# Turning half of the probability units of long tiles by a DMA exchange and VectorE squares of 32

### What does this kernel compute?

```python
def attn(q, w_qkv, w_dense):            # q: 1 x 1024 x 512; 32 query heads, 8 key/value heads, head size 128
    qkv = q @ w_qkv.T
    ...
    scores = jnp.einsum('bskgd,btkd->bkgst', qh, kh) * scale
    scores = jnp.where(causal, scores, jnp.finfo(scores.dtype).min)
    probs = jax.nn.softmax(scores, axis=-1)
    attn = jnp.einsum('bkgst,btkd->bskgd', probs, vh)
    return attn.reshape(Bq, Sq, NHEADS * HEAD_D) @ w_dense.T

x = x + _layernorm(attn(_layernorm(x), w_qkv, w_dense))
x = x + _layernorm(ffn(_layernorm(x)))  # quantised silu(x w1) * (x w3), then w2; inner size 1792
```

### What was edited?

Units 3 and 2 of the long tiles t = 3, 5, ..., 55 (27 tiles) are no longer turned on TensorE. Their scores are computed with the key columns permuted in quarters (rhs read in runs of 32 keys), for unit 2 with all keys of the last block, with a mask of its own. After normalising, the row goes to DRAM in one transfer and comes back in four with partition quarters exchanged; VectorE transposes squares of 32, ScalarE copies the hi part and VectorE makes the lo part from SBUF. The turned units of short tiles get a pair of buffers of their own (pT_short). The list of items is now built for pairs of steps: the scores of the swapped units are computed ahead, and each engine takes its items of the pairs in an order shifted by a table of offsets of its own.

```diff
+    SWAPPED = range(3, T - NT, 2)
+    SWAPS = (3, 2)
+
+    def swapped(t, u):
+        return t in SWAPPED and u in SWAPS
...
+    def pair_items(t):
+
+        g, s, last = t // NT, t % NT, TILES[t]
+        turns = [("P", t + 1, 0, h) for h in range(HG)]
+        items = [("PV", t, 0), ("E", t + 2, 3), ("PV", t, 1), turns[0], ("PV", t, 2), ("E", t + 2, 2),
+                 turns[1], ("PV", t, 3), ("PV", t, 4)]
+        for j in range(5, last + 1):
+            items += [*turns[j - 3:j - 2], ("PV", t, j)]
+        items += [("O", t), *turns[max(2, last - 2):], ("S", t + 2, 0), ("S", t + 2, 1), ("RQ", t + 3), ("Y", t, 0), ("Y", t, 1),
+                  ("E", t + 2, 0), ("Y", t, 2), ("E", t + 2, 1), ("Y", t, 3), ("T", t + 2, 3), ("A", t), ("T", t + 2, 2),
+                  ("RQ", t + 4), ("H", t + 2, 3)]
+        items += [("PV", t + 1, j) for j in range(TILES[t + 1] + 1)] + [("O", t + 1), ("H", t + 2, 2)]
+        items += [("S", t + 3, 0), ("S", t + 3, 1), ("E", t + 3, 0), ("S", t + 3, 2), ("E", t + 3, 1), ("S", t + 3, 3),
+                  ("E", t + 3, 2)]
+        if s in (3, 5):
+            items += [("RKV", g + 1, s - 3), ("RKV", g + 1, s - 2), ("D", g + 1, (s - 3) // 2)]
+        far = [("S", t + 4, u) for u in SWAPS if swapped(t + 4, u)] + [None, None]
+        items += [("Y", t + 1, 0), far[0], ("E", t + 3, 3), ("P", t + 2, 0, 0), ("Y", t + 1, 1), far[1], ("P", t + 2, 0, 1),
+                  ("Y", t + 1, 2), ("P", t + 2, 1, 0), ("Y", t + 1, 3), ("P", t + 2, 1, 1), ("A", t + 1)]
+        return [item for item in items if item]
+
+    ATTENTION = [item for t in range(2) for item in step_items(t)]
+    for t in SWAPPED:
+        ATTENTION += pair_items(t - 2)
...
+    PE_MOVES = {("S", 0, 0): -12.1, ("S", 0, 2): -14.6, ("P", 1, 1, 0): -24.3, ("S", 1, 1): 13.7, ("Y", 1, 1): 8.1,
+                ("Y", 1, 2): 7, ("P", 2, 0, 0): 13.4, ("S", 2, 0): -6.5, ("S", 2, 2): -12.9, ("S", 2, 3): -37,
...
+    def in_order(moves):
+        first, end = ATTENTION.index(("PV", 1, 0)), ATTENTION.index(("O", T - NT - 1)) + 1
+        pairs = ATTENTION[first:end]
+
+        def place(k):
+            kind, *args = pairs[k]
+            name = (kind, args[1]) if kind in ("RKV", "D") else (kind, args[0] % NT, *args[1:])
+            return k + moves.get((kind,), 0) + moves.get(name, 0)
+
+        waiting = {kind: [item for item in reversed(pairs) if item[0] == kind] for kind, *_ in pairs}
+        return [*ATTENTION[:first], *(waiting[pairs[k][0]].pop() for k in sorted(range(len(pairs)), key=place)),
+                *ATTENTION[end:]]
...
     def keys_of(t, u):
-        return TILES[t] * P + SPAN * (u + 1)
+        return (TILES[t] + 1) * P if swapped(t, u) else TILES[t] * P + SPAN * (u + 1)
...
+            def swap_away(t, u):
+                e = SWAPS.index(u)
+                sp.wait_ge(p_ready, softmax_count(t, u))
+                sp.dma_start(p_scr[e, :, 0:keys_of(t, u)], whole_row(t, u)).then_inc(swap_out[e], 16)
+
+            def swap_back(t, u):
+                e, m = SWAPS.index(u), TILES[t] + 1
+                sp.wait_ge(swap_out[e], 16 * swap_count(t, u))
+                if swap_count(t, u) > 1:
+                    sp.wait_ge(swap_turned, swap_number(t - 2, u))
+                for c in range(HG):
+                    sp.dma_start(back[e][c * SPAN:(c + 1) * SPAN, 0:m * P].rearrange("q (a x) -> q a x", a=HG),
+                                 p_scr[e, :, c * SPAN * m:(c + 1) * SPAN * m].rearrange("(a q) x -> q a x", a=HG)
+                                 ).then_inc(swap_in[e], 16)
 
...
+                if t - 3 in SWAPPED:
+                    for u in SWAPS:
+                        swap_away(t - 3, u)
+                    for u in SWAPS:
+                        swap_back(t - 3, u)
...
+            def hi_of_swap(t, u):
+                act.wait_ge(swap_turned, swap_number(t, u))
+                act.wait_ge(o_full, t - 1)
+                nc.scalar.copy(pT[0][:, 0:TILES[t] + 1, u * P:(u + 1) * P], squared(t, u)).then_inc(swap_hi, 1)
...
             def masked_max(t, h):
                 dve.wait_ge(s_full, softmax_count(t, h))
-                n = keys_of(t, h)
-                nc.vector.tensor_tensor_reduce(out=whole_row(t, h)[:, 0:n],
-                                               in0=psS[:, h % 2, score_offset(n):score_offset(n) + n],
-                                               in1=mask[:, S - n:S], scale=-SCALE, scalar=-NEG,
+                n, first, keys = keys_of(t, h), score_offset(keys_of(t, h)), mask[:, S - keys_of(t, h):S]
+                if swapped(t, h):
+                    first = BANK - n // 2
+                if h in SWAPS and t - 2 in SWAPPED and p_banks(t) == 2:
+                    dve.wait_ge(swap_out[SWAPS.index(h)], 16 * swap_count(t - 2, h))
+                out, scores = whole_row(t, h)[:, 0:n], psS[:, SOFT[t, h] % 2, first:first + n]
+                if swapped(t, h) and h == 2:
+                    dve.wait_ge(const_ready, MASK_2 + 3)
+                    out, scores = (u.rearrange("p (c x) -> p c x", c=HG) for u in (out, scores))
+                    keys = mask_2[:, :, 2 * P - n // HG:2 * P]
+                nc.vector.tensor_tensor_reduce(out=out, in0=scores, in1=keys, scale=-SCALE, scalar=-NEG,
                                                op0=ALU.add, op1=ALU.min,
-                                               accum_out=negmax[:, h:h + 1]).then_inc(s_done, 1)
+                                               accum_out=negmax[:, column(t, h)]).then_inc(s_done, 1)
...
+            def turn_squares(t, u):
+                e, m = SWAPS.index(u), TILES[t] + 1
+                dve.wait_ge(swap_in[e], 16 * HG * swap_count(t, u))
+                nc.vector.transpose(square[e][:, 0:m * P].rearrange("p (k a q) -> p a k q", k=m, a=HG),
+                                    back[e][:, 0:m * P].rearrange("p (a k x) -> p a k x", a=HG, k=m)
+                                    ).then_inc(swap_turned, 1)
+
+            def lo_of_swap(t, u):
+                dve.wait_ge(swap_hi, swap_number(t, u))
+                hi, lo = [v_[:, 0:TILES[t] + 1, u * P:(u + 1) * P] for v_ in pT]
+                lo_part(lo, squared(t, u), hi).then_inc(swap_lo, 1)
 
...
+                queries = [u[:, h * P:(h + 1) * P] for u in qT[t % 3]]
+                if swapped(t, h):
+                    for c, lo in ((0, BANK - n // 2), (2, BANK)):
+                        dst = psS[:, slot, lo:lo + n // 2].rearrange("p (c k x) -> p c k x", c=2, x=SPAN)
+                        last = product(dst, [(queries, [u[:, 0:n].rearrange("p (k c x) -> p c k x", c=HG, x=SPAN)[:, c:c + 2]
+                                                        for u in kT[e]])])
+                    key = n
                 while key < n:
                     cols = max(2 * P, min(BANK - (at_ + key) % BANK, n - key))
-                    last = product(psS[:, h % 2, at_ + key:at_ + key + cols],
-                                   [([u[:, h * P:(h + 1) * P] for u in qT[t % 3]], [u[:, key:key + cols] for u in kT[e]])])
+                    last = product(psS[:, slot, at_ + key:at_ + key + cols],
...
                 if j % TPB == 0:
-                    pe.wait_ge(t_done, TURN["P", t, j // TPB, HG - 1] + 1)
-                for k, (a, b) in enumerate(split_passes([u[:, j, :] for u in v[t // NT % 2]], [u[:, j, :] for u in pT])):
+                    pe.wait_ge(t_done, TURN["P", t, j // TPB, 1 if t in SWAPPED else HG - 1] + 1)
+                if t in SWAPPED and j == 0:
+                    pe.wait_ge(swap_lo, swap_number(t, SWAPS[-1]))
+                for k, (a, b) in enumerate(split_passes([u[:, j, :] for u in v[t // NT % 2]], [u[:, j, :] for u in pT_of(t)])):
```

More of the change, by code:

```diff
@@ L80, in step_items @@
             shares = [[], [0], [1], []] if following else [[], [0, 1], [], [2]]
-        exps = [("E", t + 1, h) for h in range(HG) if following]
+        exps = [("E", t + 1, h) for h in range(HG) if following and not swapped(t + 1, h)]
         for h in range(HG):
             items.append(("P", t, 0, h))
-            if following:
+            if following and not swapped(t + 1, h):
                 items.append(("S", t + 1, h))
@@ L90, in step_items @@
             items += [("Y", t - 1, head) for head in shares[h]]
-            if h == 2 and t + 2 < T:
+            if t == 0 and h == 2:
+                items.append(("RQ", 2))
+            if t == 1 and h == 0:
+                items.append(("RQ", 3))
+            if h == 2 and T - NT <= t < T - 2:
                 items.append(("RQ", t + 2))
@@ L94, in step_items @@
                 items.append(("RKV", g + 1, (s - 4) * 2 + h // 2))
+        if t == 1:
+            return items + [("P", t, 1, 0), *exps, ("Y", t - 1, 2), ("P", t, 1, 1), ("Y", t - 1, 3), ("P", t, 1, 2),
+                            ("P", t, 1, 3), ("A", t - 1), ("S", 3, 3), ("S", 3, 2)]
         if two:
@@ L107, in step_items @@
             items.append(("zeros",))
+        if t == 0:
+            items.append(("mask",))
         if last:
```

(89 more changed lines are left out.)

2 lines of the change are left out of this document (1 added, 1 removed), and 20 rows, old and new, of tables (ACT_MOVES, DVE_MOVES, PE_MOVES).

### What does the profiler show before the change?

One profiled execution on the slowest core, in us unless ns is written; L12 is line 12 of the kernel. 1 busy time (PEld: TensorE's weight loads), 2 busy tenths in 40 slices (PEclk: granted clock), 3 DMA queues, 4 the chain that ended last, 5 costly groups with the idle time before them and its releaser, 6 DMA issues.

```text
span 1226.1 us, 18328 instructions
## 1 busy us (share of the span) xinstructions
PE 1201.5 (98%) x6188; PEld 1001.3 (82%) x6188; DVE 775.5 (63%) x1941; ACT 610.3 (50%) x1387; POOL 686.3 (56%) x806
## 2 busy tenths in 40 slices
PE   9999999999999999999999999999999899999996
PEld 7788888878888888888888888888888778888885
DVE  4554545466666666666666666666666866655668
ACT  6433242255756666666566666666658631111111
POOL 7744555333834735635545536535675667776645
PEclk9999999999999999999999999999999999999998
DMA  6444554341131231121131131221512011001101
GB/s 217 139 163 172 181 192 160 138 138 18 27 95 18 35 87 27 27 87 27 26 93 20 26 95 27 37 79 25 147 18 61 1 52 52 14 38 51 52 0 69
DMA packets 160835, 89.76 MB, mean 73 GB/s; under 512 B 137584, under 2 KB 145776, under 8 KB 157424
## 3 DMA queue, kind: packets, MB, share of 16 engines
q1 hardware_dynamic: 160752, 88.72, 25.0%
HBM read 61.43 MB, written 27.26 MB: 72 GB/s over the span
## 4 chain that ended last, share of the span: by engine, by line
PE 90%; DVE 5%; ACT 3%; DMA 1%; issue 0%; POOL 0%; SPq 0%; POOLq 0%; ACTq 0%
PE psS L1169 26%; PE psOY L1281 16%; PE psOY L1169 14%; PE psOY L1296 13%; PE psT L1169 10%; PE psT L1265 10%; DVE pT_lo L888 1%; PE psS L1317 1%; ACT pT_hi L738 1%; DVE y L1011 1%; DVE oT_lo L888 0%; ACT probs_short L743 0%; PE psS L1181 0%; ACT oT_hi L858 0%; PE psS L1175 0%
## 5 line engine op out<-in xcount | busy, mean ns | idle before, releaser
L888 DVE TENSOR_TENSOR pT_lo<-psT,pT_hi 128x512 fp32r<-128x512 f32 (+3 forms) x384 | 211.8, 553 | 76.0 <-ACT pT_hi L738 73.0
L513 POOL TENSOR_SCALAR probs_long<-probs_long,rsum 128x928 f32<-128x928 f32 (+7 forms) x124 | 115.5, 931 | 251.8 <-DVE rsum L952 251.1
L738 ACT CAST pT_hi<-psT 128x512 fp32r<-128x512 f32 (+3 forms) x384 | 182.3, 477 | 65.3 <-PE psT L1265 63.0
L1169 PE MATMUL psS<-kT_hi,qT_hi 128*128 128x256 f32 (+8 forms) x384 | 148.1, 386 | 0.0
L743 ACT ACTIVATE probs_long<-probs_long,negmax 128x928 f32<-128x928 f32 (+7 forms) x124 | 119.0, 960 | 36.1 <-DVE negmax L944 35.9
L1265 PE MATMUL psT<-ident,probs_long 128*128 128x128 f32 x812 | 131.6, 275 | 1.3 <-DVE pT_lo L888 0.2
L1265 PEld LDWEIGHTS psT<-ident,probs_long 128*128 128x128 f32 x812 | 99.0, 140 | 39.1 <-DVE pT_lo L888 22.4
L1169 PE MATMUL psS<-kT_hi,qT_lo 128*128 128x256 f32 (+8 forms) x384 | 127.6, 332 | 0.0
L1169 PE MATMUL psS<-kT_lo,qT_hi 128*128 128x256 f32 (+8 forms) x384 | 127.0, 331 | 0.0
L944 DVE CUSTOM_DVE_ANT_0 probs_long<-psS,mask 128x928 f32<-128x928 f32 (+7 forms) x124 | 120.8, 975 | 4.1 <-PE psS L1169 2.2
L1281 PE MATMUL psOY<-pT_hi,v_hi 128*128 128x512 f32 x288 | 118.2, 410 | 2.5 <-DVE pT_lo L888 2.5
(11 more groups left out here) (168 smaller groups left out, 2967.5 us busy)
## 6 DMA issues: line engine op xcount, KB each, us to landing
q_raw<-q_scr SPq DMA_DIRECT2D x256, 64.0 KB, 2.4
raw<-in_w_qk SPq DMA_DIRECT2D x10, 1024.0 KB, 5.9
q_scr<-cB SPq DMA_DIRECT2D x16, 512.0 KB, 2.6
q_scr<-cA SPq DMA_DIRECT2D x16, 512.0 KB, 2.6
raw_wd<-in_w_dense SPq DMA_DIRECT2D x8, 1024.0 KB, 7.7
raw_up<-in_w_up SPq DMA_DIRECT2D x7, 1024.0 KB, 4.9
v_scr<-vout SPq DMA_DIRECT2D x16, 256.0 KB, 2.3
kT_lo<-k_scr SPq DMA_DIRECT2D x8, 512.0 KB, 4.6
```

What stands on the lines that cost most here:

```text
L513: nc.gpsimd.tensor_scalar(row, row, rsum[:, h:h + 1], 1.0, ALU.mult, ALU.mult).then_inc(p_ready, 1)
L738: nc.scalar.copy(dst, src).then_inc(t_hi, 1)
L888: return nc.vector.tensor_tensor(dst, source, hi.bitcast(F32), ALU.subtract)
L1169: last = nc.tensor.matmul(dst, a, b, start=(start and k == 0), stop=(stop and k == len(terms) - 1), skip_group_check=resumed)
```

### How long did it take before?

| what | before |
|---|---|
| median of 3 runs | 1229.44 us (1228.57 to 1230.32) |
| the profiled execution: its own time | 1227.88 us |
| its span in the trace | 1226.1 us |
| TensorE busy, whole span | 1201.5 us (98%) |
| VectorE, ScalarE, GpSimd busy, whole span | 775.5, 610.3, 686.3 us |
| from 400 to 500 us: TensorE, VectorE, ScalarE, GpSimd | 99.7, 65.5, 63.1, 54.8 us, granted clock 1.00 |
| the same stretch: mean busy share of the DMA engines | 0.23, 48 GB/s |
| chain that ended last: TensorE's share | 90%, of it the turns of probabilities 10% |

### Did it help?

The kernel now needs 3.5% less time.

The changed kernel took 1185.74 us (median of 4 runs, 1184.06 to 1186.24), the kernel before 1229.01 us on the same footing. The ratio of the times is 0.9645, 95% interval 0.9629 to 0.9662: 43.3 us off, where 32 were forecast. The profiled execution took 1184.06 us. First the page of after: span, busy time of each engine, and the chain that ended last by engine and line.

The account below looks back on a forecast made before the run. TensorE, 99.7% busy in attention (400 to 500 us), was taken as the bound, so only work taken off it would help. Sum: 1229.4 - 38 + 1 + 5 = 1197 us, range 1186 to 1212.

Parts of the forecast that it names:

- The direction: Whole kernel: forecast to get faster, chance 0.89; within 0.2% 0.03, slower 0.08.
- 348 turns: Long tiles in attention: 128x128 transposes taken off TensorE at 110 ns each, 38 us, all on the path.
- the 1 us for 32 more key columns in one unit: TensorE scores of unit 2: three passes over the added columns, about 0.04 us per tile, 1 us in all.
- 5 us of new waits: TensorE in attention: allowance of 5 us for queues in a new fixed order with VectorE at 80%.
- this loss of short waits: TensorE in attention: fewer short waits for pT_lo, as long tiles use the two turn banks half as much; no size.
- Its opening sentence: Attention, 250 to 830 us: TensorE busy 99.7% (400 to 500 us), so only work taken off it shortens the kernel.
- strongest way to slower: Attention: chain from normalised row to low part late for each of 27 pairs; at 2 us, 1246 us; slower 0.08.
- the two tiles of look-ahead: Exchange in attention: transfers of 2.6 and 4.6 us run two tiles, some 20 us, ahead and should mostly be hidden.
- The VectorE term: Attention: VectorE gets 54 transposes over 44,500 columns, roughly 50 us, raising it from 66% to about 80% of the stretch.

### Why the prediction missed its range by 0.3 us

Forecast were 1197 us with a range of 1186 to 1212; measured were 1185.7. The direction was right, the gain of 43.3 us was put at 32. In what follows a turn is a 128x128 transpose of probabilities on TensorE; VectorE and ScalarE then cast it out of one of two PSUM banks.

**The main cause of the gain.** 348 turns left TensorE, which bounds the kernel, and they were on the path in full. The prediction priced them at 110 ns each, 38 us, from the distance between successive starts. With 348 dummy turns put back into the changed kernel, on which no engine waits, it took 1223.2 us, 37 to 39 us more: 107 to 112 ns each. This step was right, and so was the 1 us for 32 more key columns in one unit (1.4 us by the starts).

**The step that failed: 5 us of new waits on TensorE.** The prediction added them because VectorE would reach 80% of the stretch with all queues in a fixed order. VectorE did reach 79%, but the gaps on TensorE went down by 5 us. By the starts of its matmuls TensorE had 11.3 us of gaps (distances beyond the usual one) in attention before and 6.3 after; its weight loads waited for an emptied turn bank 58 times (18.5 us) before and 3 times (1.2 us) after. The prediction named this loss of short waits and gave it no number; a term of +5 should have been one of -5, and with it the sum is 1187. Its opening sentence, that only work taken off TensorE shortens the kernel, rested on a busy share of 99.7% and failed with it: one gap of 0.29 us, at 404.4 us, stands in the timeline of before where no idle time is printed. That such gaps cost time was shown in the old kernel: with the casts of units 2 and 3 of the long tiles cut short and all turns kept it took 1219.0 us, 8 to 9 less, with TensorE's work unchanged. And the changed kernel with the 348 dummy turns is still 4.5 us faster than before (2.8 to 6.3 by the interval); this is where the rest of the gain sits. How it divides between freer turn banks and the new order was not measured. Without the tables of offsets, but with the casts moved, the turns waited 15 times (5.1 us), which points to the banks for most of it, though TensorE stood still elsewhere in that run.

**Why the casts had to move too.** In the old order, with 240 of the 348 turns left out and their casts kept, 26 us came off TensorE and the kernel gained only 10 to 11: the waits for an emptied bank grew from 18.5 to 34.4 us. The exchange takes the casts of half the units of the long tiles out of the two PSUM banks as well. That the casts held the gain back is read from these waits; the old order with both the turns out and the casts moved was not run.

**The slower side hung on the order.** The prediction's strongest way to slower was a chain of row, exchange, square, cast and low part that comes late for each pair, at 2 us a pair. With the tables of offsets not applied, same instructions, same transfers, the kernel took 1318.6 us, 133 us more than the change and 90 more than before. So a danger was named, but its size was far off, and its cause mostly another: with the exchange taken out as well it still took 1298.2 us. The waits were for row maxima that stood behind the squares and low parts in VectorE's queue, 25 waits of up to 5 us (83.8 us in all in the trace). After such a wait TensorE ran at a granted clock of 0.50 for some microseconds; of the 124 us by which the profiled execution was longer, 83 were idle time of TensorE and 41 were longer busy time for the same matmuls, at a mean granted clock of 0.966 for 0.996. What the tables bring is not a refinement: they carry the sign of the result. The trace of before holds no run of the new order and so could not show whether they were good; the two tiles of look-ahead that the prediction relied on were not enough by themselves.

**The VectorE term.** The prediction put the 54 VectorE transposes at roughly 50 us. Their records add up to 55.2 us, 1.02 us each, and VectorE's busy time rose by 43.8 us over the whole span; the low parts took 7 us less, and records of operations in a row overlap a little. That VectorE's share was harmless does not mean slack: 54 more transposes of 512 columns on it, 28 us more busy time, made the kernel 11 us slower (1196.7 us).

What stays open: which of the four tables, or which few moves, hold the 133 us. No run applied a part of them.

### What carries over to other kernels?

Price an operation on a pipelined engine by the distance between starts, and look in the same rows for distances that are too long: here a busy share of over 99% in attention hid 9 us of gaps. When work moves from a full engine to one that becomes 80% busy, ask which small operation will stand behind the new large ones in its fixed queue, and who waits for that one; here the order in the queues was worth three times the saving. When an operation moves off an engine, look at what still holds its buffers: here the turns left out without their casts paid less than half.

### What did the runs show of the hardware?

- In this stream a run of turns in fp32 also makes the matmul behind it dearer. In the timeline of after, a run of four starts 0.35 us ahead of the next matmul, which then takes 0.31 us to its successor in place of 0.23:

```profile
410.72 0.60 PE L1451 MATMUL psT<-ident,probs_long 128*128 128x128 f32 x4
411.07 0.47 PE L1348 MATMUL psS<-kT_hi,qT_hi 128*128 128x512 f32 x1
411.38 0.39 PE L1348 MATMUL psS<-kT_lo,qT_hi 128*128 128x512 f32 x1
411.61 0.39 PE L1348 MATMUL psS<-kT_hi,qT_lo 128*128 128x512 f32 x1
```

  In the kernel before, near 422 us, the distances are the same within 0.01 us. By the mean distances of both kernels in attention a single turn stands 0.03 us ahead of the next matmul and adds 0.083 there, about 0.11 us together, and each further turn in the run adds 0.107.
- Keys read in runs of 32 with stride cost TensorE no more than plain ones: 512-column score matmuls of swapped units follow each other at 0.23 to 0.24 us (412.54, 412.78, 413.01, 413.25).
- A VectorE transpose of 768 columns in fp32 has 0.88 us to its successor (517.78 to 518.66 us in the kernel without tables) and one of 640 has 0.75 (412.90 to 413.65 us in the changed kernel), so 128 columns more take 0.13 us, about 1 ns a column. The Trainium skill, "Vector Engine (DVE) Microarchitecture Reference", section 3.8, states one element per cycle per lane for it; a steady pace per column agrees with that.
- Issue is not free: in the kernel without tables the eight read-backs of a pair of units took 3.7 us to issue on one queue (from 534.26 us), more than the 2.3 us that the last took to land; eight query loads on the same queue took 5.0 us (from 515.61 us).
